# One block for projection and attention: first maxima on three key chunks, value and modulation products between them

### What does this kernel compute?

```python
mod = (silu(c) @ wmod).reshape(4, 6, 1, 256)             # sa, ca, ga, sb, cb, gb
h = layernorm(x) * (1 + ca) + sa                         # x: 4 x 2048 x 256
k, v, q = split(h @ w_in.T)                              # 16 heads of 16
logits = q @ k.T / 4 + bias[i - j]                       # bias: 16 bumps per head
x = x + ga * (softmax(logits) @ v)
h = layernorm(x) * (1 + cb) + sb
x = x + gb * fp4_linear(silu(fp4_linear(h, w_gate)) * fp4_linear(h, w_up), w_down)
# fp4_linear rounds both operands to a 4-bit grid, one scale per 16; ga, gb kept at least 0.25 in size
```

### What was edited?

The two blocks become one, and the engines run on from projection to attention without meeting. Keys of three chunks and the queries of head 0 are loaded as soon as these are stored; the first 12 maxima of head 0's first chunk of queries and 4 of its second need only them. The last two value projections join the four modulation pieces as fillers between maxima. Part buffers of the last chunk lie in the query slots. Three of the four weight-scaling pieces move into and behind the maxima, the gates behind the second shift. At the end, three weight copies go from DVE to ScalarE, the later rows' variance and scales go from DVE to GpSimd, the first row tile is modulated on DVE and the second normalised by ScalarE, and the first transposes of the FFN go ahead of a value product.

```diff
+            slot_of = lambda g, m: m - FC if g == NCK - 1 else m
+        first_parts = ([(0, x) for x in range(TPC, ITEMS)] + [(1, x) for x in range(ITEMS - TPC, ITEMS)]
+                       + [(0, x) for x in range(TPC)] + [(1, x) for x in range(ITEMS - TPC)])
+        MERGED = ITEMS + TPC
+        FILLED_AT = (1, 2, 4, 5, 7, 8, 10, 11, 13, 15, 17, 19)
+        DVE_JOBS = 6
+        TURNED_AT = (14, 16, 19)
# sync: early load, last quarter later
+        def load_first_stack(sp):
+            for side in SIDES:
+                sp.dma_start(k_st[side:side + STACK, 0, CH:], rows_of(k_scr, 0)[:, CH:]).then_inc(s_kearly, 16)
+                sp.dma_start(q_st[side:side + STACK, 0, :], rows_of(q_scr, 0)).then_inc(s_qst[0], 16)
+                    if g == NCK - 1:
+                        sp.wait_ge(s_part[0], 16 * NC)
+                        sp.wait_ge(s_part[FC], 16 * (NCK - 1))
+                        sp.wait_ge(s_scale, 1)
+                        load_first_stack(sp)
...
-                    load_stacks(sp, 0)
+                load_last_quarter(sp)
# scalar, projection: the last part of a chunk's first unit ahead of modulate(3)
+                            if g == NCK - 2:
+                                middle(n - 1, units[j - 1])
                             modulate(g + 1)
# tensor
-                    for s in range(LEAD):
-                        for x in range(ITEMS):
-                            if s == 0 and x % TPC == TPC - 1:
-                                mod_rows(x // TPC)
-                            if s == 1 and x == FIRST_SHIFT:
-                                pe.wait_ge(s_pick, 2 + 2 * len(SIDES))
-                                shift_rows(0, bank_of(0, -1))
-                            max_part(s, x)
+                    for n in range(LEAD * ITEMS):
+                        if n == MERGED + FIRST_SHIFT:
+                            pe.wait_ge(s_pick, 2 + 2 * len(SIDES))
+                            pe.wait_ge(s_vst, NCK)
+                            shift_rows(0, bank_of(0, -1))
+                        max_part(*first_parts[n], n)
+                        if n in FILLED_AT:
+                            at = FILLED_AT.index(n)
+                            if at < 2 * TPC:
+                                project_values(pe, NCK - 2 + at // TPC, at % TPC)
+                            else:
+                                mod_rows(at - 2 * TPC)
...
-                    for j in range(2, NQ - 1):
-                        values(STEPS - 1, j)
                     pe.wait_ge(s_q, 1)
...
                     last.then_inc(s_tx, 1)
+                    for j in range(2, NQ - 1):
+                        values(STEPS - 1, j)
                     gate_up(0)
# vector
+                    dve.wait_ge(s_gpart, 1)
+                    for n in range(MERGED + 1):
+                        row_part(*first_parts[n], n)
+                    merge(0, MERGED)
+                    scale_weights(1)
+                    for n in range(MERGED + 1, LEAD * ITEMS):
+                        row_part(*first_parts[n], n)
+                        if n == MERGED + ITEMS // 2:
+                            scale_weights(2)
+                    merge(1)
+                    dve.wait_ge(s_vst, NCK)
                     nc.vector.memset(p_acc[:, :], 0.0).then_inc(s_setup, 1)
-                    for x in range(ITEMS):
-                        row_part(0, x)
-                    row_part(1, 0)
-                    merge(0)
-                    for x in range(1, ITEMS):
-                        row_part(1, x)
-                    merge(1)
+                    scale_weights(3)
...
-                    for t in range(LAG):
-                        nc.vector.tensor_scalar(h0[:, t, :], X[:, t, :], rstd[:, t:t + 1], nmr[:, t:t + 1],
-                                                ALU.mult, ALU.add).then_inc(s_hin, 1)
+                    first = chain(dve, s_first)
+                    first(nc.vector.tensor_scalar(src[:, 0:D], X[:, 0, :], rstd[:, 0:1], nmr[:, 0:1], ALU.mult, ALU.add))
+                    first(nc.vector.tensor_tensor(src[:, 0:D], src[:, 0:D], mod_row[:, CB, :], ALU.mult))
+                    first(nc.vector.tensor_tensor(src[:, 0:D], src[:, 0:D], mod_row[:, SB, :], ALU.add))
...
                         if t == 0:
                             row_statistics(1, TPC, T)
-                            variance(1, TPC, T)
-                            row_scales(1, TPC, T)
# gpsimd
                     row_shift(0)
                     store_shift(0)
-                    gates()
                     row_shift(1)
                     for i in range(STEPS):
...
+                        if i == 0:
+                            gates()
...
+                    modulated(3)
+                    row_scales(TPC, T)
```

More of the change, by code:

```diff
@@ L188, in adaln_block_kernel @@
             assert FR % len(weight_units) == 0 and WP % BLOCK == 0
-            values_of = [[g] if g < NCK - 2 else [] for g in range(NCK - 1)] + [[NCK - 2, NCK - 1]]
+            values_of = [[g] if g < NCK - 2 else [] for g in range(NCK)]
             is_q = lambda m: m < FC
+            slot_of = lambda g, m: m - FC if g == NCK - 1 else m
+            assert NC < NCK - 1
             LOW = lambda m: 1 if is_q(m) else 2
@@ new lines, in first_sync, with load_x, load_wmod, stored @@
+            def first_sync(sp):
+                def load_x(g):
+                    sp.dma_start(X[:, g * TPC:(g + 1) * TPC, :],
+                                 x_in[g * CH:(g + 1) * CH, :].rearrange("(t p) d -> p t d", p=P)).then_inc(s_x[g], 16)
+                def load_wmod(lo, hi, done):
+                    sp.dma_start(wmod_sb[:, :, lo * D:hi * D],
+                                 wmod[:, lo * D:hi * D].rearrange("(f p) n -> p f n", p=P)).then_inc(done, 16)
+                sp.dma_start(small[:], small_in[:, :]).then_inc(s_small, 16)
+                load_x(0)
+                load_wmod(0, 2, s_wmod01)
+                sp.dma_start(winT[:], w_inT.rearrange("(f p) e -> p f e", p=P)).then_inc(s_win, 16)
+                for g in range(1, NCK):
+                    load_x(g)
+                load_wmod(2, 6, s_wmod25)
+                sp.dma_start(f_raw[:, 0:DN].rearrange("p (t d) -> p t d", d=D),
+                             w_gu.rearrange("(t p) d -> p t d", p=P)).then_inc(s_fload, 16)
+                sp.dma_start(f_raw[:, DN:].rearrange("p (t d) -> p t d", d=FF),
+                             w_down.rearrange("(t p) d -> p t d", p=P)).then_inc(s_fload, 16)
+                for g in range(NCK):
+                    rg = NCK - 1 - g
+                    if g == NCK - 1:
[3 more added lines that the diff above has]
+                        load_first_stack(sp)
+                    for j, m in enumerate(chunk_units[g]):
+                        sp.wait_ge(s_lo, first_unit[g] + j + 1)
+                        sp.wait_ge(s_mid, first_unit[g] + j + 1)
+                        scr, at, f = (q_scr, g, m) if is_q(m) else (k_scr, rg, m - FC)
+                        sp.dma_start(scr[f * P:(f + 1) * P, :, at * CH:(at + 1) * CH],
+                                     part[:, slot_of(g, m), :, :]).then_inc(s_part[m], 16)
+                    if g == NC - 1:
+                        sp.wait_ge(s_gpart, 1)
+                        for k in range(2):
+                            sp.dma_start(g_scr[k].rearrange("h (s w) -> (h s) w", w=GW), gpart[:, k, :]).then_inc(s_gst, 16)
+                        sp.wait_ge(s_gst, 32)
+                        load_max_table(sp, 0)
+                def stored(m):
+                    sp.wait_ge(s_part[m], 16 * (NC if is_q(m) else NCK))
+                stored(FC)
+                load_last_quarter(sp)
+                for f in range(1, FC):
+                    stored(f)
+                    stored(FC + f)
@@ new lines, in first_gpsimd @@
+            def first_gpsimd(pool):
+                nc.gpsimd.memset(k_st[:, :, :], SHIFT_SCALE).then_inc(s_scale, 1)
+                nc.gpsimd.memset(v_st[:, :, :, HD:HD + 1], 1.0)
+                for g in range(NCK):
+                    for j, m in enumerate(chunk_units[g]):
+                        n = first_unit[g] + j
+                        pool.wait_ge(s_hi, n + 1)
+                        nc.gpsimd.tensor_single_scalar(part[:, slot_of(g, m), SMALL(m), :], part[:, slot_of(g, m), 0, :], 1.0 / QK_SCALE,
+                                                       ALU.mult).then_inc(s_lo, 1)
@@ new lines, in first_scalar, with root, bumps, modulate @@
+            def first_scalar(act):
+                act.wait_ge(s_small, 16)
+                nc.scalar.activation(c_act[:], c_raw, ACT.Silu).then_inc(s_silu, 1)
+                for k in range(KD, KG):
+                    nc.scalar.activation(bump[:, k, :], rel, ACT.Square, bias=offs[:, k:k + 1],
+                                         scale=-1.0).then_inc(s_sqa, 1)
+                def root(n):
+                    act.wait_ge(s_var, n + 1)
```

(190 more changed lines are left out.)

373 lines of the change are left out of this document (95 added, 278 removed).

### What does the profiler show before the change?

One profiled execution on the slowest core, in us unless ns is written; L12 is line 12 of the kernel. 1 busy time (PEld: TensorE's weight loads), 2 busy tenths in 40 slices (PEclk: granted clock), 3 DMA queues, 4 the chain that ended last, 5 costly groups with the idle time before them and its releaser, 6 DMA issues. The chain is left out here.

```text
span 550.3 us, 19001 instructions; the slowest of 8 cores (542.7 to 550.3 us)
## 1 busy us (share of the span) xinstructions
PE 507.2 (92%) x7842; PEld 212.2 (39%) x7842; DVE 471.2 (86%) x1371; ACT 356.1 (65%) x726; POOL 224.7 (41%) x443
## 2 busy tenths in 40 slices
PE   2799789899999999999999999999899998499995
PEld 2566532233333333333333333333233333255553
DVE  6766768799999999999999999999789577889994
ACT  6298401688888888887878888888768773122220
POOL 4144305324475676576766622432223343213100
PEclk9899955699999999999999999999989999699998
DMA  8833691115145243452342434423411000000000
GB/s 250 256 117 129 211 215 44 56 25 138 50 110 143 62 115 90 113 118 70 91 136 67 115 92 104 124 88 93 122 48 32 3 2 1 0 10 20 10 20 20
DMA packets 22614, 48.26 MB, mean 88 GB/s; under 512 B 4736, under 2 KB 14208, under 8 KB 22528
## 3 DMA queue, kind: packets, MB, share of 16 engines
q1 hardware_dynamic: 20480, 46.90, 31.2%
q0 software_dynamic: 2048, 0.15, 0.3%
HBM read 40.92 MB, written 5.96 MB: 85 GB/s over the span
## 5 line engine op out<-in xcount | busy, mean ns | idle before, releaser
L980 DVE CUSTOM_DVE_ANT_0 part_out<-p_max,sum_tab 128x512 bf16<-128x512 f32 x512 | 323.6, 686 | 33.3 <-PE p_max L694 29.7
L914 ACT ACTIVATE probs<-p_log 128x512 f32<-128x512 f32 x512 | 265.8, 603 | 72.8 <-PE p_log L712 72.2
L694 PE MATMUL p_max<-k_st,q_st 48*32 48x512 f16 x2048 | 190.6, 403 | 7.1 <-DVE part_max L980 3.9
L703 PE MATMUL p_log<-q_st,k_st 50*32 50x512 f16 x2048 | 162.5, 387 | 0.0
L712 PE MATMUL p_log<-bias_win,pick 64*32 64x512 f16 x2048 | 161.9, 384 | 0.2 <-issue 0.2
L724 PE MATMUL p_acc<-probs,v_st 128*17 128x512 f32 x1024 | 136.8, 604 | 0.0
L703 PEld LDWEIGHTS p_log<-q_st,k_st 50*32 50x32 f16 x2048 | 44.4, 92 | 119.0 <-ACT probs L914 101.9
L694 PEld LDWEIGHTS p_max<-k_st,q_st 48*32 48x32 f16 x2048 | 51.9, 92 | 65.8 <-DVE part_max L980 45.2
L1163 POOL DMA_DIRECT2D q_st<-shiftT x64 | 37.1, 579 | 73.4 <-ACT shiftT L904 73.1
L712 PEld LDWEIGHTS p_log<-bias_win,pick 64*32 64x32 f16 x2048 | 52.4, 94 | 21.6 <-issue 2.6
L834 PE MATMUL p_max<-wguT,qT 128*128 128x512 f32 (+1 forms) x96 | 41.6, 586 | 5.9 <-DVE f_raw L1133 4.9
(11 more groups left out here) (131 smaller groups left out, 554.4 us busy)
## 6 DMA issues: line engine op xcount, KB each, us to landing
bias_win<-g_scr SPq DMA_DIRECT2D x64, 190.0 KB, 3.1
sum_tab<-g_scr SPq DMA_DIRECT2D x16, 736.0 KB, 5.7
k_st<-k_scr SPq DMA_DIRECT2D x32, 192.0 KB, 3.9
k_scr<-part SPq DMA_DIRECT2D x8, 384.0 KB, 2.9
q_st<-q_scr SPq DMA_DIRECT2D x32, 96.0 KB, 3.4
X<-in_x SPq DMA_DIRECT2D x4, 512.0 KB, 11.7
q_scr<-part SPq DMA_DIRECT2D x4, 384.0 KB, 2.8
f_raw<-in_w_gu SPq DMA_DIRECT2D x1, 1408.0 KB, 16.5
```

Of the source, the lines that this page charges most:

```text
L694: last = nc.tensor.matmul(p_max[lo:lo + COLS, max_slot(s, x), :], q_st[side:side + STACK, b, at + lo:at + lo + COLS], k_st[side:side + STA ...
L703: nc.tensor.matmul(p_log[lo:lo + COLS, bank_of(i, POS_LOG[kt]), :], k_st[side:side + rows, stack(i), kt * P + lo:kt * P + lo + COLS], q_st ...
L914: nc.scalar.activation(probs[:, kt, :], p_log[:, bank_of(i, POS_LOG[kt]), :], ACT.Exp).then_inc(s_prob, 1)
L980: nc.vector.tensor_tensor_reduce(out=part_out[:, max_slot(s, x), :], in0=p_max[:, max_slot(s, x), :], in1=sum_tab[:, buf(s), at:at + CH], ...
```

### How long did it take before?

| | before |
|---|---|
| time, median of two runs | 551.09 us |
| profiled execution: its time, its span | 552.22 us, 550.3 us |
| span of the cores | 542.7 to 550.3 us |
| busy: TensorE, DVE, ScalarE, GpSimd | 507.2, 471.2, 356.1, 224.7 us |
| one max reduction on DVE (L980) | 686 ns busy, 512 of them |
| product for a maximum (L694) | 403 ns busy, 2048 of them |
| store of key parts, issue to landing | 2.9 us |
| load of a key stack, of a query stack | 3.9 us, 3.4 us |

### What did the forecast say?

The prediction saw the head bound by DVE's idling and the 32 maxima before the first logits, the tail by DVE's pace in the FFN. Sum: 551.1 - 1 (head) - 4.1 - 1 (tail) = 545 us, range 538 to 555.

### What happened to the run time?

The kernel needs nearly the same time, 0.33% more.

The changed kernel took 553.71 us (median of 43 runs) against 551.45 us for the kernel before, measured beside it (42 runs): a ratio of 1.0033, 95% interval 1.0019 to 1.0048. It is slower by 0.3%, within 2%. The profiled execution's slowest core spans 554.3 us against 550.3.

A forecast was written before the change was run, and what follows sets the result against it.

The forecast's parts named there:

- a head shorter by 1: Start of kernel up to the first step: earlier first maximum, fillers, slow clock and faster first step together about -1 us.
- a tail shorter by 5.1: FFN at the end, at DVE's pace: 4.1 us from work moved to GpSimd, about 1 from modulation and transposes.
- The first maximum 7 us earlier: Head: key load no longer waits for the last chunk; issued near 58.8, landed near 62.8 after 4 us.
- The stretch with its fillers 31 us: First maximum to first logits: 20 maxima with fillers about 19 us, last 12 maxima and two scalings 11.3.
- 2.5 us of slow clock: Head: TensorE idles some 4 us ahead of the first maximum; a few slow microseconds until denser fillers, costing 2.5.
- A faster first step and the gates out of the way: Head, first attention step: 2 to 3 us less, the gates no longer being ahead of the second shift.
- The later rows' variance and scales off DVE: Tail: statistics and scales from 472.61 to 476.77 leave DVE for GpSimd, 4.1 us on a DVE-bound path.
- The further 1 us: Tail: first rows' modulation on DVE removes a 1.42 us wait, transposes go earlier, ScalarE copies take some back: about -1.
- The strongest way to the other side: Head: clock stays 0.50 through all fillers, values 14.9 and modulation rows 8.3 us; head loses about 13, kernel 559 us.

### Why was the prediction wrong?

The main cause of the measured outcome: the new head costs 5 us and the new tail gives back 4. The head costs because the first maximum starts only 5.6 us earlier (71.7 to 66.1, mean of eight cores), while the way from it to the first logits grows by 11.0 us (22.9 to 33.9), since the last two value projections on TensorE and two weight-scaling pieces on DVE now lie between the maxima. Both had been done in time in which these engines had nothing else to do. With the scaling alone put back to the end of DVE's projection work the stretch was 30.5 us, with the values alone put back ahead of the first maximum 29.2, with both 24.8, so they are 9.1 of the 11.0 us. The last 1.9 us were not isolated, and their cause stays open.

Forecast were 545 us (538 to 555), from a head shorter by 1 and a tail shorter by 5.1. That the time lies inside this range is no merit of the sum: the head went the other way. Point by point, as means of eight cores:

- The first maximum 7 us earlier, at 62.8: it came at 66.1, 3.3 us late. This is the first step that failed. It took the early key load to be issued at 58.8 and to land as promptly as before, in 4 us. It was issued at 61.0, because the third chunk's key store, which it waits for, held it back until 6.5 us after the store's own issue, and the first maximum started 5.1 us after the load's issue. With the bias table's load moved behind that store the load was issued at 58.4, as forecast, but took until 66.0 (the kernel 552.74 us, ratio 1.0036), while the share of busy transfer engines was 0.91 to 1.09 on core 5. So an earlier issue did not bring the keys earlier: the transfers of that time are the limit. The forecast had the wait for the store too short by 2.2 us and the landing of the loads by 1.1.
- The stretch with its fillers 31 us, plus 2.5 us of slow clock, 33.5 in all: measured 33.9. This step held, also in its clock: on core 5 0.50 at the first pieces (2.07 us each), 1.00 from 75 us on (1.13 us each). The forecast set it against one core of the kernel before, on which the first maximum starts at 69.91 us and the stretch takes 24.7; the means are 71.7 and 22.9. For the first logits before, both give 94.6, so this does not change the sum. When the clock comes back was partly luck: in the run with the scaling put back one core had six slow value pieces and 33.2 us where the others had 29.4 to 31.8.
- A faster first step and the gates out of the way, 2 to 3 us: from first logits to first output copy it took 20.4 us against 20.7. This is the second step that failed, mis-sized by about 2 us; no row stood behind it. The clock was back at 0.56 in 101 to 112 us on core 5, after a stretch in which DVE was full and TensorE was busy 4.8 of 11.9 us, and the third scaling piece stood ahead of the first step's maxima. With all scaling pieces back in the projection the same distance was 20.1 us, so that piece is no more than 0.3 us of it.
- The tail 5.1 us shorter: 4.1. The later rows' variance and scales off DVE gave what was forecast, 4.2 us (from 5.6 to 1.4 us on every core). The further 1 us, from the first rows and the reordered transposes, is the one mis-sized: up to the later rows' statistics DVE was 0.6 us earlier, and the rest of the tail took 0.6 us more. With the tail's changes alone the time behind the last exponential was 90.5 against 94.7 us, and the kernel took 547.28 us (ratio 0.987, 0.9767 to 0.9972).
- The strongest way to the other side was a clock of 0.50 through all the fillers, for 559 us, 8 us above the kernel before. It did not happen: the kernel became slower by 2.3 us, with a clock that came back.

Sum: forecast -1 and -5.1; measured +5.1 and -4.1. Of the 6.1 us that the head missed, 3.3 are the late first maximum, 0.4 the stretch and 2.4 the first step.

The Trainium skill bears on two of these. Its page "DMA: Bandwidth & Descriptors", section "Queues, rings and completion order", says that a transfer's completion count lands only behind the earlier writes of the same transfer engine. The traces agree as far as they go: the early load followed the key store's issue by 6.5 us with the table's load issued 0.4 us ahead of the store, and by 4.8 us with it behind (means of eight cores). Its page "TensorE: Matmul & The Clock Gate", section "HAM oscillation — how this bites in real kernels", says that waits for transfers between short bursts let the clock fall to its lower level; here the granted clock was 1.00 up to 62 us and 0.50 from 64 us on core 5, inside the 9.5 us wait for the first keys.

### What carries over to other kernels?

Before work is moved to fill a gap, ask whether it already sits in one: here two engines were idle while the keys travelled, and the change emptied that time to fill places where every microsecond counted. An earlier permission to issue a load was worth nothing here while the transfer engines were full (issued 2.7 us earlier, first maximum 0.1 us earlier); read their share in that window first. A wait named in a trace may only show another queue's delay: with the memset moved ahead of most maxima, the 4.1 us that TensorE had waited for it were gone and nothing was gained (554.44 us, ratio 1.0043), because DVE's maxima were what TensorE then waited for. And a change of two parts hides what each is worth: with the tail's part alone the kernel took 547.28 us (ratio 0.987), and the head's part took that gain away again.

### What did the runs show of the hardware?

- The granted clock fell to 0.50 while TensorE was busy. With the values projected ahead, it was 1.00 at 65 to 70 us on core 5; then came maxima alone (48 rows by 32 columns each), busy 4.57 of 5 us, and it was 0.59, then 0.50 with maxima and modulation pieces at 5.00 of 5 us busy.
- Cores ran the same stretch of the same kernel at different clocks. In the kernel before, from the first maximum to the first logits, the clock was 0.84 on core 1 and 0.83 on core 3, which took 19.3 us, and 0.50 for most of it on the other six, which took 23.5 to 24.7 us.
- A store and the loads behind it shared one delay. With a 736 KB load issued ahead of a 384 KB store, the store held the next load back for 6.5 us and the maximum that needed that load started 5.1 us after its issue; with the order turned it was 4.8 and 7.6 us (means of eight cores).
- Small operations on GpSimd on 128x4 elements took 0.20 to 0.23 us from 479.65 us on and 0.60 to 1.13 us from 482.8 on, in one chain. Each of the slow ones ran beside an elementwise operation of DVE on 960 elements and ended within 0.1 us of its end (487.48 and 487.43 us, 488.70 and 488.62); beside DVE's reduction of 960 elements, from 480.51 to 481.66 us, they took 0.20 to 0.23 us. GpSimd's lines, and two of DVE's:

```profile
479.65 0.21 POOL L1347 TENSOR_TENSOR ln_tmp<-ln_stat 128x4 f32<-128x4 f32 x1
...
481.38 0.20 POOL L1353 TENSOR_TENSOR ln_tmp<-ln_tmp 128x4 f32<-128x4 f32 x1
...
486.37 1.11 POOL L1359 TENSOR_TENSOR ln_tmp<-ln_tmp,rstd 128x4 f32<-128x4 f32 x1
487.57 1.13 POOL L1360 TENSOR_SCALAR nmr<-ln_tmp 128x4 f32<-128x4 f32 x1
```

```profile
486.27 1.16 DVE L1178 TENSOR_TENSOR f_raw<-f_raw 128x960 f32<-128x960 f32 x1
487.46 1.16 DVE L1182 TENSOR_TENSOR qd<-f_raw 128x960 f32<-128x960 f32 x1
```
